# Two more streams in a transformer kernel: the second batch's attention and the fourth batch's last layers in buffers of their own

**Profile.** How to read it: one execution, slowest core, us unless ns; L and a number is a source line. 1 busy time by engine, 2 the same in 40 slices (tenths; PEclk the granted TensorE clock), 3 DMA queues, 4 the chain that set the end, 5 groups by cost and what they waited for, 6 DMA issues and landing times.

```text
span 1977.4 us, 37985 instructions
## 1 busy us (share of the span) xinstructions
PE 1635.5 (83%) x13911; PEld 1062.8 (54%) x13911; DVE 1107.4 (56%) x2039; ACT 1206.2 (61%) x2797; POOL 786.6 (40%) x654
## 2 busy tenths in 40 slices
PE   3875388888888998989888998899797996788886
PEld 2224365245566766634665775634574784556463
DVE  4124711537877445665869355664866546574663
ACT  3853167554654988477655987379454883265572
POOL 2530323534424456165416346256316333252540
PEclk7886678778797999899888999899898998799997
DMA  5000334011112442010003541011003450010110
GB/s 159 1 1 1 91 107 136 18 44 33 26 28 94 124 131 67 3 43 23 17 7 102 154 127 34 6 31 25 12 7 110 140 146 28 22 40 10 33 25 11
DMA packets 77467, 109.58 MB, mean 55 GB/s; under 512 B 13936, under 2 KB 38756, under 8 KB 77156
## 3 DMA queue, kind: packets, MB, share of 16 engines
q1 hardware_dynamic: 71587, 98.24, 17.3%
q0 software_dynamic: 4096, 8.40, 1.3%
q10 hardware_dynamic: 1600, 0.52, 0.1%
HBM read 74.40 MB, written 15.93 MB: 46 GB/s over the span
## 4 chain that ended last, share of the span: by engine, by line
PE 49%; DVE 19%; ACT 15%; issue 8%; POOL 8%; ACTq 0%; DMA 0%; DVEq 0%; POOLq 0%
PE PX L893 5%; PE PX L1288 4%; PE PX L1308 4%; PE PX L1118 4%; PE PX L1221 3%; ACT back_arena L1597 3%; PE PX L941 3%; PE PX L1242 2%; PE PX L1131 2%; POOL front_arena L2302 2%; ACT front_arena L1432 2%; ACT middle_arena L1545 2%; PE PX L1344 2%; PE PX L1232 2%; PE PX L1325 2%
## 5 line engine op out<-in xcount | busy, mean ns | idle before, releaser
L1432 ACT ACTIVATE front_arena<-PX 128x1024 f32<-128x1024 f32 (+3 forms) x352 | 272.1, 821 | 107.0 <-PE PX L941 105.4
L2365 POOL TENSOR_TENSOR back_arena<-back_arena 128x512 f32<-128x512 f32 x128 | 190.5, 1493 | 330.4 <-DVE back_arena L2160 330.2
L2302 POOL TENSOR_TENSOR front_arena<-front_arena,tri 128x256 f32<-128x256 f32 x234 | 182.3, 795 | 300.7 <-ACT front_arena L1432 300.0
L1597 ACT ACTIVATE back_arena<-PX,fnm 128x128 f32<-128x128 f32 x512 | 181.7, 374 | 84.5 <-DVE fnm L2167 84.1
L1288 PE MATMUL PX<-wqkv,hT 128*128 128x512 f32 x384 | 217.9, 659 | 9.6 <-ACT hT L1558 8.2
L2370 POOL TENSOR_TENSOR fy<-fm,minus_half 128x16 f32<-128x16 f32 x64 | 191.9, 2998 | 51.9 <-DVE fm L2183 50.6
L893 PE MATMUL PX<-front_arena 128*32 128x512 f32 (+3 forms) x1408 | 171.2, 562 | 38.6 <-POOL front_arena L2302 34.4
L2167 DVE TENSOR_REDUCE fnm<-PX 128x4 f32<-128x512 f32 x128 | 88.2, 689 | 130.4 <-PE PX L1308 129.0
L1308 PE MATMUL PX<-back_arena 64*64 64x128 f32 x2048 | 142.7, 279 | 0.1
L941 PE MATMUL PX<-front_arena 32*128 32x512 f16 (+3 forms) x768 | 123.6, 355 | 20.7 <-ACT front_arena L1432 11.9
L1308 PEld LDWEIGHTS PX<-back_arena 64*64 64x64 f32 x2048 | 111.1, 135 | 54.5 <-issue 53.7
(11 more groups left out here) (303 smaller groups left out, 3483.1 us busy)
## 6 DMA issues: line engine op xcount, KB each, us to landing
back_arena<-back_arena SPq DMA_DIRECT2D x128, 128.0 KB, 2.3
W<-in_W SPq DMA_DIRECT2D x44, 258.0 KB, 3.1
W<-in_W SPq DMA_DIRECT2D x44, 256.0 KB, 3.0
middle_arena<-in_W SPq DMA_DIRECT2D x39, 258.0 KB, 3.1
middle_arena<-in_W SPq DMA_DIRECT2D x39, 256.0 KB, 3.2
xpos<-x_tables SPq DMA_DIRECT2D x64, 128.0 KB, 2.1
y_rows<-middle_arena SPq DMA_DIRECT2D x20, 256.0 KB, 3.7
middle_arena<-x_rows SPq DMA_DIRECT2D x8, 512.0 KB, 4.1
```

Source lines behind the costliest of these rows:

```text
L1432: act.activation(pb[:, :, 0:n], p[:, :, 0:n], ACT.Exp, scale=INV_SQRT_HD).then_inc(freed(b, "S", half, g, kc, jp), 1)
L1597: ins = act.activation(fP[:, h, :], p[:, c:c + 128], ACT.Exp, bias=fnm[:, h:h + 1], accum_out=fden[:, h:h + 1])
L2302: pool.tensor_tensor(pb, pb, tri[:, :].unsqueeze(1).to_broadcast([128, 2, 128]), ALU.mult).then_inc(sg("masked"), 1)
L2365: pool.tensor_tensor(T1[k % 2][:, hs, :], T1[k % 2][:, hs, :], T2[:, hs, :], ALU.add).then_inc(sg("rot"), 1)
```

**Starting point.**

| | before |
|---|---|
| time, median of 3 runs | 1969.76 us (1969.01 to 1973.41) |
| profiled execution | 1979.32 us, its span 1977.4 us |
| TensorE matmul (PE) busy | 1635.5 us, 83% |
| VectorE (DVE) busy | 1107.4 us, 56% |
| ScalarE (ACT) busy | 1206.2 us, 61% |
| GpSimd (POOL) busy | 786.6 us, 40% |
| chain that ended last | PE 49%, DVE 19%, ACT 15%, issue 8%, POOL 8% |
| mean granted TensorE clock | 0.888 of full |

**Task.**

```python
x = L0_attn_hidden                                   # (4, 1024, 128)
x = _layernorm(x + _L0_attn_ref(x, ...))             # global causal attention, then local attention (window 32)
x = _layernorm(x + _L0_ffn_ref(x, ...))              # mixture of 8 experts, top 2
x = _layernorm(x + _L1_attn_ref(x, ...))             # linear attention
x = _layernorm(x + _L1_ffn_ref(x, ...))              # 2 layers: 8 heads of 64, window 64, rotary, gated feed-forward

# _L1_ffn_ref, one layer
q, k, v = jnp.split(shift_token(x) @ wqkv, 3, axis=-1)
q, k = rotary_xpos(l2norm(q) * qs, l2norm(k) * ksc)
x = x + local_attention(q, k, v) @ wo
h = layernorm(shift_token(x)) * lg + lb
a, g = jnp.split(h @ w1 + b1, 2, axis=-1)
x = x + (a * gelu(g)) @ w2 + b2
```

**Change tried.** The second batch's F steps become a stream G with buffers of their own, carved from `back_arena`, which grows from 61440 to 61984 bytes for each partition. The fourth batch's B steps become a stream C in buffers carved from `front_arena`, `middle_arena` and `R`. The raw weights move to `middle_arena`, the first batch gives up its borrowed places, and `pairs_behind` is 1 for every batch. The step that fetches and prepares the last layers' tables (the first of B) moves from place 338 of the list to place 25. Semaphores of the two new streams get names of their own. `RUNS` and `BANKS` are written anew:

- F and G (batches 0 and 1) are interleaved from step 13 of the list; M of the first batch lies at steps 260 to 377, and G ends at step 372.
- From 378 to 449 the list has B steps of the first batch with a few M steps of the second; the third batch's F begins at 450.
- C begins at step 1517, one after the last M step, and the third batch's last four B steps are spread through its first 90.

```diff
-STREAMS = ("F", "M", "B")
+STREAMS = ("F", "G", "M", "B", "C")
+EARLY = (1,)
+FRONT_OF = {"F": tuple(b for b in range(B) if b not in EARLY), "G": EARLY}
+LAST = (B - 1,)
+BACK_OF = {"B": tuple(b for b in range(B) if b not in LAST), "C": LAST}
...
-F157 M3 F1 M1 F2 M3 F1 M3 F4 M1 F1 M2 F5 M2 F2 M1 F3 M1 F1 M1 F2 M4 F1 M3
...
-M1 B4 M1 B4 M2 B2 M1 B1 M1 B2 M1 B1 M2 B2 M2 B1 M4 B3 M1 B1 M2 B1 M1 B212
+F13 G2 F2 G1 F2 G2 F3 B1 F3 G1 F2 G1 F2 G1 F2 G2 F6 G1 F6 G1 F5 G1 F1 G1
...
+M1 G1 M2 G1 M2 G5 M3 G1 M1 G2 M15 G1 M3 G5 M3 G2 M2 G1 M5 G1 M5 B16 M1 B12
+M2 B9 M1 B19 M1 B11 F1 B10 F1 B4 F1 B1 F1 B3 M1 B3 F1 M1 F1 B4 F1 M2 B2 M1
...
+M1 B4 M3 B3 M1 B1 M1 B1 M3 C1 B1 C5 B1 C12 B1 C69 B1 C124
...
 def pairs_behind(b):
-    return 2 if b == 0 else 1
+    return 1
...
-        ba = arena("back_arena", 60 * 1024)
+        ba = arena("back_arena", 61984)
...
+        early_xT = carve(ba, [128, PAD + S])
+        early_R = carve(ba, [128, NT, 128])
+        early_room = front_room(ba, ba[1], early_xT, early_R, early_rden, *early_st)
+        def room(b):
+            return early_room if b in EARLY else late_room
...
+        last = Room()
+        fa[1] = 0
+        last.SQb = carve(fa, [128, 16, DH])
+        last.T1 = [carve(fa, [128, 16, DH]) for _ in range(2)]
...
+        ma[1] = 0
+        last.fOT = carve(ma, [128, 4, 512])
+        last.U = carve(ma, [128, 3, 512])
+        last.Xb, last.Nb = (carve(ma, [128, NT, 128]) for _ in range(2))
...
+        def rest_room(b):
+            return last if b in LAST else main
...
-        ba[1] = 0
+        ma[1] = 0
...
-        def weight_places(b):
-            return W12 + (more_w if b == 0 else [])
...
-        def numerator_places(b):
-            return P + (more_p if b == 0 else [])
+        def of_back(b, name):
+            return sg(name + "_last" if b in LAST else name)
+        def of_front(b, name):
+            return sg(name + "_early" if b in EARLY else name)
...
-                interleave(front(), middle(), back())
+                interleave(front(), attention_layers(EARLY), middle(), back(), last_layers(LAST))
```

More of the change, by code:

```diff
@@ L32 @@
 XRING = 3
-ZEROS = 7
+ZEROS = 8
 SCRATCH = 4096
@@ L299 @@
[L299 to L305, removed]
@@ L323 @@
+B1 M1 B2 M1 B4 M1 B4 M2 B3 M1 B1 M1 B4 M1 B3 M1 B9 M1 B1 M4 B5 M2 B3 M1
+B1 M3 B5 M3 B6 M1 B4 M1 B1 M2 B1 M3 B3 M1 B2 M2 B3 M1 B2 M1 B1 M1 B1 M1
+B1 M4 B3 M1 B1 M1 B1 M3 C1 B1 C5 B1 C12 B1 C69 B1 C124
 """
 def order():
-    at, out = {"F": 0, "M": 0, "B": 0}, []
+    at, out = {who: 0 for who in STREAMS}, []
     for run in RUNS.split():
@@ L355, in kinds @@
     n, rest = label[0], label[1:]
-    if n in ("At", "wo", "rk", "eo", "lM") and who != "B" or (n, rest) == ("gate", (0,)):
+    if n in ("At", "wo", "rk", "eo", "lM") and who not in BACK_OF or (n, rest) == ("gate", (0,)):
         return ["N"]
-    if who == "F":
+    if who in ("F", "G"):
         if n == "S":
@@ L392, in plan @@
     t.add("D", "w_kv")
-    steps = {"F": FRONT, "M": MIDDLE, "B": BACK}
+    steps = {"F": FRONT, "G": FRONT, "M": MIDDLE, "B": BACK, "C": BACK}
     begun = False
@@ L512, in build, with front_room @@
[L512 to L521, removed]
+        class Room:
+            pass
+        def front_room(ar, start, xT, R, rden, st_a, st_m, st_y):
+            z = Room()
+            z.xT, z.R, z.rden, z.st_a, z.st_m, z.st_y = xT, R, rden, st_a, st_m, st_y
+            z.QK = carve(ar, [128, NT, 160])
+            z.QR = carve(ar, [128, NT, 160])
+            z.arena_rope = carve(ar, [128, NT, 160])
+            z.st_i = z.arena_rope[:, 0, :].bitcast(I32)
+            z.hs_a, z.hs_m, z.hs_y, z.hs_t = (z.arena_rope[:, 1 + i, :] for i in range(4))
+            z.Qs = carve(ar, [128, NT, GQ, KV, 4, HD], F16)
+            z.Ks = carve(ar, [128, NT, KV, 4, HD], F16)
+            z.QKsq = carve(ar, [128, NT, 160])
+            ar[1] = start
+            z.N = carve(ar, [128, NT, 128])
+            ar[1] = start
+            z.QT = carve(ar, [128, GQ, S], F16)
+            z.KT = carve(ar, [128, PAD + S], F16)
+            z.At = carve(ar, [128, NT // 2, 128])
+            z.AT = carve(ar, [128, 512])
+            z.P = [carve(ar, [128, 1024]) for _ in range(PRING)]
+            z.OT = carve(ar, [128, KV, 512])
+            z.Vaug = carve(ar, [128, NT, KV, 32])
+            ar[1] -= 2 * NT * KV * 32
+            z.Vwin = carve(ar, [128, 16, KV, 2, 16])
+            z.Av = z.At.rearrange("p t (g j d) -> p t g j d", g=KV, j=GQ)
+            return z
@@ L567, in build @@
         fqT = carve(ba, [128, 4, 128])
-        fkT_at = ba[1]
+        GL = [carve(ba, [128, 512]) for _ in range(2)]
+        ba[1] = (61984 - 4096 - 6144) // 4
+        kept_at = ba[1]
         fkT = carve(ba, [128, 4, 2, 2, 64])
         U = carve(ba, [128, 3, 512])
-        GL_both = carve(ba, [128, 1024])
-        GL = [GL_both[:, 512 * i:512 * i + 512] for i in range(2)]
+        ba[1] = 0
+        early_xT = carve(ba, [128, PAD + S])
+        early_R = carve(ba, [128, NT, 128])
+        early_rden = carve(ba, [128, 64])
@@ new lines, in build @@
+        early_st = [carve(ba, [128, NT]) for _ in range(3)]
+        early_room = front_room(ba, ba[1], early_xT, early_R, early_rden, *early_st)
+        assert ba[1] <= kept_at
+        def room(b):
+            return early_room if b in EARLY else late_room
+        main = Room()
+        main.xpos, main.Xb, main.Nb, main.Qb, main.hT, main.xTb = xpos, Xb, Nb, Qb, hT, xTb
+        main.fss, main.fm, main.fy, main.fnm, main.fden, main.frd = fss, fm, fy, fnm, fden, frd
+        main.bs_a, main.bs_m, main.bs_y = bs_a, bs_m, bs_y
@@ new lines, in build @@
+        main.SQb, main.T1, main.T2, main.V, main.Vsh, main.fP, main.fPT = SQb, T1, T2, V, Vsh, fP, fPT
+        main.fOT, main.fqT, main.fkT, main.U, main.GL = fOT, fqT, fkT, U, GL
+        last = Room()
+        fa[1] = 0
+        last.SQb = carve(fa, [128, 16, DH])
+        last.T1 = [carve(fa, [128, 16, DH]) for _ in range(2)]
+        last.T2 = carve(fa, [128, 16, DH])
+        last.V = [carve(fa, [128, INNER]) for _ in range(VRING)]
+        last.Vsh = [carve(fa, [128, INNER]) for _ in range(VRING)]
@@ new lines, in build @@
+        last.fP = carve(fa, [128, 8, 128])
+        last.fPT = carve(fa, [128, 8, 128])
+        last.fqT = carve(fa, [128, 4, 128])
+        last.fkT = carve(fa, [128, 4, 2, 2, 64])
+        ma[1] = 0
+        last.fOT = carve(ma, [128, 4, 512])
+        last.U = carve(ma, [128, 3, 512])
+        last.GL = [carve(ma, [128, 512]) for _ in range(2)]
+        last.Xb, last.Nb = (carve(ma, [128, NT, 128]) for _ in range(2))
+        last.hT = carve(ma, [128, S])
+        last.xTb = carve(ma, [128, 512])
@@ new lines, in build @@
+        last.Qb = carve(ma, [128, NT // 2, 128])
+        last.fss, last.fm, last.fy = (carve(ma, [128, 16]) for _ in range(3))
+        last.fnm, last.fden, last.frd = (carve(ma, [128, 8]) for _ in range(3))
+        last.bs_a, last.bs_m, last.bs_y = (carve(ma, [128, 4]) for _ in range(3))
+        last.xpos = [R[:, 2 * i:2 * i + 2, :].rearrange("p a (b c) -> p a b c", b=2) for i in range(TRING)]
+        for y in (main, last):
+            y.Nv = y.Nb[:, :, :].rearrange("p (T w) d -> p T w d", w=2)
@@ L627, in back_at, with interleave @@
         def back_at(b, *label):
-            return b * len(BACK) + B_AT[label]
-        def interleave(front, middle, back):
-            todo = {"F": front, "M": middle, "B": back}
+            return PLACE[b] * len(BACK) + B_AT[label]
+        def interleave(front, early, middle, back, last):
+            todo = {"F": front, "G": early, "M": middle, "B": back, "C": last}
             due = {who: next(g, None) for who, g in todo.items()}
@@ L637, in interleave @@
                     assert due[who] is None or due[who] >= done, (who, done, due[who])
-            assert due == {"F": None, "M": None, "B": None}, due
+            assert due == {who: None for who in STREAMS}, due
         def spread(ap):
@@ L857, in to_t @@
                     p = fill(pe, b, "toT", i)
-                    at = {0: 6 * b, 1: 6 * b + 2, 2: 6 * b + 4, 3: 4 * b}[i]
-                    source = sg("src" if i < 3 else "mid_src")
+                    at = 6 * TURN[b] + 2 * i if i < 3 else 4 * b
+                    source = of_front(b, "src") if i < 3 else sg("mid_src")
                     pe.wait_ge(source, at + 1)
@@ L1009, in front, with attention_layers @@
                     pe.matmul(slot("w_kv")[:, 0:64], raw["downT"], raw["up"], start=True, stop=True).then_inc(filled("w_kv"), 1)
-                    for b in range(B):
+                    yield from attention_layers(FRONT_OF["F"])
+                def attention_layers(of):
+                    for b in of:
+                        z = room(b)
                         for a in range(2):
                             yield front_at(b, "toT", a)
-                            to_t(b, a, N, in_order)
+                            to_t(b, a, z.N, in_order)
```

(69 more changed lines are left out.)

684 lines of the change are left out of this document (372 added, 312 removed).

**Forecast.** TensorE was taken to bound the kernel and to be starved where the change acts. The terms summed as 40 + 20 + 10 + 5 - 10 - 14 - 5 = 46 us less, giving 1924 us, range 1880 to 1962.

**Outcome.** The edit saved 2.5% of the run time.

The changed kernel takes 1920.97 us (median of 4 runs, 1918.34 to 1924.5) against 1969.38 us for the kernel before (4 runs, 1958.94 to 1973.41); the ratio is 0.9748, 95% interval 0.9715 to 0.9781. Two later measurements on other chips gave 0.9701 (0.9670 to 0.9732) and 0.9720 (0.9676 to 0.9764). The predicted time was 1924 us. One of the nine executions of the kernel with a filler (experiment 6) fell into a slower state, 2588.64 us at a mean granted clock of 0.547, and is left out of its median.

What follows compares the result with a forecast made beforehand.

Steps and rivals of the forecast that it cites:

- Step 1: 150 to 250 us: of 53.4 us idle some 40 come back; the 46.6 us of matmuls shrink by about 10.
- Step 2: 50 to 150 and 250 to 400 us: of 42.5 us idle some 20 come back.
- Step 3: First batch's experts and linear attention lose filler, about 10 us; its last layers run nearly alone, 14 us idle.
- Step 4: Early in the kernel VectorE meets the wait for the second set of weights: 5 us lost.
- Step 5: At the end, the previous batch's last steps overlap the last batch's chain from norm to first turned tile: 5 us back.
- the head's terms: The prediction's terms for the list up to the end of the second batch's linear attention, together 41 us.
- The strongest case for slower: Early setups serialised by VectorE and ScalarE, under 15 us back; batch 0 alone and weight wait cost 35; 1990 us; slower 0.15.

Runs made afterwards that it cites:

- experiment 6: The changed kernel with the third batch's first 40 F steps drawn forward to steps 340 to 450 and banks of steps 335 to 700 chosen anew: 1965.8 us.

**Why the prediction was right.**

**What made the kernel faster.** The main cause is the second batch's attention running beside the first's. Between 150 and 250 us the kernel before had only 46.6 us of matmuls, because VectorE was setting up attention, first the first batch's local attention and then the second batch's, and nothing else was there to multiply (34.1 us of waits for the last VectorE step of these setups). The changed kernel has 84.7 us of matmuls there and 5.1 us of that wait. With the second batch's attention put back into the common stream and the rest of the change kept, the kernel took 1987.9 us instead of 1918.0 on the same chip: 70 us. Some 40 of them only pay for what the change gave up (below). The new head, that is the list up to the end of the second batch's linear attention, with the old order behind it gave 33 us (1939.4 against 1972.6), and the new order of the middle by itself 14 (1958.8 against 1972.6). The separate stream for the last batch's last layers gave nothing that could be told from zero: 1921.3 us without it, against 1918.0 to 1921.0 with it on other chips.

**Step 1: of the hole of 53.4 us between 150 and 250 us some 40 come back, and its matmuls shrink by 10 through the clock.** This holds. Idle time there fell from 53.4 to 15.3 us, 38 back. The granted clock over the 100 us rose from 0.64 to 0.93, that is from mostly the lower level (1.2 GHz) to mostly the higher (2.4 GHz). Up to the end of the second batch's linear attention the same matmuls took 22 us less than in the profile before, but only 9 less than in the trace of a second kernel whose list is the old one up to there, in which they took 659.2 us instead of 672.4. The 10 of the forecast lie in that range. That the overlap did it is shown by undoing it alone: with the second batch's attention back in the common stream the same 100 us hold 55.9 us of matmuls at a clock of 0.66. The Trainium skill, "TensorE: Matmul & The Clock Gate", section "What's actually happening", says that the default is the throttled clock and activity releases it; the trace agrees, with the clock at 0.59 beside 19.2 us of matmuls in 50 and at 0.97 beside 44.0, though not tightly: 37.7 us stand beside 0.69 in 50:100 of the changed kernel and 38.0 beside 0.92 in 350:400.

**Step 2: some 20 us come back in 50:150 and 250:400.** This fails. Idle time in these 250 us grew from 42.4 to 57.5 us. In 50:150 it stayed (17.8 and 17.0), and in 250:400 it rose from 24.6 to 40.6. Of the 24.6 us, 18.3 were waits for GpSimd, which masks results of ScalarE's exponential before the value product. They were not filled: 16.1 are left, and 12.3 of these are one wait. The waits of TensorE in 250:400, the kernel before, then the changed one, and what GpSimd of the changed kernel did before that mask:

```profile
PE PX L893 <- POOL front_arena L2302: 18.3, 10, 6.4
```

```profile
PE PX L968 <- POOL back_arena L2457: 16.1, 6, 12.3
PE PX L1201 <- DMA W<-in_W: 5.3, 5, 1.8
PE PX L1201 <- DMA middle_arena<-in_W: 2.3, 4, 1.3
```

```profile
281.29 1.20 POOL L2482 DMA_INDIRECT x_rows<-X,rows  x1 [1.41 <-DVE rows L2100]
...
290.38 0.96 POOL L2482 DMA_INDIRECT x_rows<-X,rows  x1 [0.30 <-issue]
291.37 0.73 POOL L2457 TENSOR_TENSOR back_arena<-back_arena,tri 128x256 f32<-128x256 f32 x1
```

GpSimd issues eight gathers of the first batch's expert rows ahead of the second batch's mask (L2457), and TensorE stands from 279.8 to 292.2 us. Then come 7.6 us of waits for expert weights (L1201), which the kernel before did not have there; with the weight places alone given up it waited 9.7 us for them between 230 and 400 us. So part of the price of four places instead of seven stands in the changed kernel itself. That the rest of the rise comes from the second batch's attention being nearly spent by then is not shown.

**Step 3: less filler for the first batch's experts, linear attention and last layers, 24 us against it.** The direction holds. From 400 to 500 us there are 66.3 us of matmuls where there were 83.2, at a clock of 0.65 instead of 0.82. These 17 us and the 16 of step 2 make 33 against the 24 priced, by windows of time and not of equal work, and with the waits for weights among them. The new hole does not yield to what lies at hand: with the third batch's first 40 attention steps drawn into it the kernel took 1965.8 us instead of 1918.0, and VectorE, for which TensorE already waits there, had 56.2 us of work in 95 instead of 48.9. The PSUM banks were chosen anew in that run, so how much of its loss is this cause's stays open.

**Step 4: VectorE meets the wait for the second set of weights early, 5 us.** This fails. VectorE waits 0.2 us there, and then prepares the tables for 10.6 us (2.1 of them a wait for TensorE). Even that was not in the way: with the table step moved behind the start of both attentions the kernel took 1927.2 us, against 1919.7 beside it.

**Step 5: the last batch's own stream overlaps the end of the batch before, 5 us.** This is not shown either way. With the stream undone the kernel took 1921.3 us, a ratio to the kernel before of 0.977 (0.971 to 0.983) against 0.970 to 0.975 with it, and 5 us are 0.0025. The stream can begin only one step after the last linear attention and overlaps four steps. Behind the end of that attention the kernel took 279.4 us with the stream undone and 272.7 to 277.6 with it, in one trace and in three.

**What the prediction left out.** First, the first batch gives up borrowed places and the longer lag of its value products. In the kernel before, giving them up costs 40 us (2012.7 against 1972.4): with the weight places alone given up 15, with the lag alone cut from two pairs to one 16. The new stream had to earn that back before it earned anything. Second, the new order of the middle: with it alone put into the kernel before, TensorE's idle time between the ends of the second and the fourth batch's linear attention was 95.5 us instead of 110.4, and the kernel 14 us faster. The prediction has no term for it. The sum of the forecast, 46 us, met the measured 48 because the head's terms were too high by about 8 (41 forecast, 33 measured), the 5 us of the last batch's stream can't be seen, and the missing term of the middle, 14, is about as large. Within the head it was luck too: the 20 us of step 2 did not come, and the 40 us for the given up places were in no term. The mechanism, matmuls of one early batch during the setup of the other, was right and carries the result; that the size fits is in good part luck.

**The strongest case for slower**, that both early batches reach their setups together and block each other on VectorE, did not come about. The second batch's setup keeps VectorE from 38.7 to 80.3 us, beside the first batch's score products, for which VectorE had 6.9 us of work in 50:100 in the kernel before; it has 29.4 there now, of 50. It was not free: the matmuls in 50:100 fell from 44.6 to 37.7 us and the clock from 0.89 to 0.69.

**What to carry to other kernels.**

When a second copy of a stage is to fill the holes of the first, ask what the buffers that it takes were used for: here they, and the longer lag that they allowed, carried 40 us in the serial order, more than the 33 that the new head won net, and undoing the overlap alone made the kernel slower than it had been at the start. Price a filled hole twice, as idle time and as the faster matmuls behind it: with the overlap undone alone, 27 of the 64 us that the head lost were slower matmuls. Take such a split from more than one trace of each kernel. And look at which engine ends the waits in a hole before choosing a filler; here steps that begin with VectorE work did not fill a hole in which TensorE waits for VectorE. And look at what a shared engine issues in front of a short step that TensorE needs: eight gathers ahead of one mask went with a wait of 12.3 us.

**What the runs showed of the hardware.**

The total matmul busy time fell by 21 us (1635.5 to 1614.5) with the same 13911 matmuls, beside a mean clock that rose from 0.888 to 0.900. Most of the spread between runs of one program goes with the granted clock: of 13 executions of the kernel before on one chip the fastest took 1956.6 us at a mean clock of 0.896 and the slowest 1984.2 at 0.884. A lag of one more pair between score and value products was worth 16 us where one batch ran alone; from 40 to 150 us TensorE waited 2.3 us for GpSimd's masks with it and 15.6 without. With a lag of one pair, two further places for the results changed nothing that could be measured (1984.3 against 1985.3 us).
